# Two cross-attention layers and an MLP: stages in another order, and exponentials per head on ScalarE

## The chip, the core and the metric

The kernel runs on one core of a Trainium2 chip. The metric is the time of one execution on the device in microseconds. TensorE multiplies matrices into PSUM, VectorE, ScalarE and GpSimd work on rows of 128 partitions, and SyncE (SP) issues DMAs. In the profile they are PE (weight loads: PEld), DVE, ACT, POOL and SP.

## The reference

Four sequences of 512 rows of width 512 go through two cross-attention layers of 16 heads of size 128 over a context of 64 rows, then through an MLP of inner width 2048. In each layer one learned key and value row (`bias_k`, `bias_v`) is added to the 64.

```python
def _cross_attention(q_in, kv_in, wq, bq, wk, bk, wv, bv, wo, bo, bias_k, bias_v):
    qh = (q_in @ wq + bq).reshape(b, q_len, H, K)
    kh = (kv_in @ wk + bk).reshape(b, t, H, K)
    vh = (kv_in @ wv + bv).reshape(b, t, H, K)
    kh = jnp.concatenate([kh, bias_k], axis=1)
    vh = jnp.concatenate([vh, bias_v], axis=1)
    weights = jax.nn.softmax(jnp.einsum('bqhk,bthk->bhqt', qh, kh) / scale, axis=-1)
    ctx = jnp.einsum('bhqt,bthk->bqhk', weights, vh).reshape(b, q_len, H * K)
    return ctx @ wo + bo
...
x = x + _cross_attention(_layer_norm(x, ln1), ctx_2048, ...)
x = x + _cross_attention(_layer_norm(x, ln2), ctx_2048, ...)
return x + gelu(_layer_norm(x, ln_mlp) @ w_fc1 + b_fc1) @ w_fc2 + b_fc2
```

## The kernel before

The rows are cut into T = 16 tiles of 128 rows, four per sequence. Since the context has only 64 rows, the weights are multiplied with it first. Precision comes from pairs of fp16 numbers: a value is scaled, rounded to fp16 (the high half, ScalarE or GpSimd), and the remainder is rounded again (the low half, VectorE). A product of two such pairs takes three matmuls.

A layer has these stages, which TensorE runs in this order:

- K: `kv_pair(l, 0, j)`, L966, keys of two heads from `wk` and the transposed context.
- M: `m_head(l, h)`, L978 and L986, for each head query weights times keys, in PSUM `pair0` or `pair1` by the head's parity. ScalarE (`m_head`, L549) makes the four high halves, VectorE (`m_lo`, L718) the low ones, and the next head of the parity waits for `s_mlo`. The scale of each group of eight heads (`m_scale`) needs a maximum over partitions that GpSimd gives (`all_max`, L391).
- V: `kv_pair(l, 1, j)`, values. Meanwhile VectorE takes maxima of the output weights and values (`magnitude`, L678) and of the MLP's weights (`look_mag`, L726, from blocks that ScalarE's queue loads in `look_at`). The first rows are normalised: `row_stats` and `norm_rows` on VectorE, `rstd_of` on GpSimd, `rows_hi` on ScalarE, `rows_lo` on GpSimd, and a transposing DMA (`turn_rows`) on SP's queue.
- Logits of tiles 0 and 1 (`logits`, L1023), then VW: `vw_pair`, L1004, values times output weights in six PSUM banks, two of which are `pair0` after tile 0's logits have left it. ScalarE makes high halves (`vw_hi`, L575), VectorE low halves (`vw_lo`, L749). The scale needs another `all_max`, behind which `tile_top(base)` stands. GpSimd sums the 16 weighted rows of `bias_v` (`crow_part`, L427 and L433), eight before the row statistics and eight after.
- Attention: for i = 2 to 15 TensorE runs `logits(i)` and `attend(i - 2)` (L1043), 24 matmuls each. Per tile, VectorE evicts the logits (L759), takes each head's maximum (L762), negates it (`ntop`, L765) and subtracts it from the tile (L768). ScalarE exponentiates the negated maxima (L581, the learned row's share) and the tile in one pass (L583). VectorE sums (`tile_sums`, L774 to L780), GpSimd multiplies by the reciprocal (`normalise`, L422), ScalarE rounds (`probs_hi`, L589), VectorE makes the low half (`probs_lo`, L786), SP transposes both (`turn_hi`, `turn_lo`) for `attend`, and `tile_out` (L792) adds the result to x.

The MLP runs over four batches of four tiles: `fc1` (L1058), GELU on ScalarE (L654), high half on GpSimd (L513), low half on VectorE (L936), `fc2` (L1073). Weights become fp16 pairs block by block (`w_hi` on GpSimd, `w_lo` on VectorE) during the first batch. Its rows (`MLP0` onward) are normalised with the buffers `xh` and `xs` of the attention tiles, the first four in tiles 13 to 15 of layer 1. Each engine runs its own list in order, written out by hand, with semaphores between them.

## Time and profile before

| | |
|---|---|
| median of three runs | 1017.58 us (1015.65 to 1018.79) |
| profiled execution, time | 1017.91 us |
| profiled execution, span of the core | 1016.1 us |
| PE busy | 927.8 us (91%) |
| DVE busy | 655.1 us (64%) |
| POOL busy | 403.1 us (40%) |
| ACT busy | 280.2 us (28%) |
| mean granted clock of TensorE | 0.973 of full speed |

The span runs from the first to the last instruction, and the time has some 1.8 us more around it. A busy share is an average over stages with different limits, and a busy TensorE may run at half its clock, so the rows below cut the span into stages.

### The profile page before, as it was taken

To read this page: it belongs to the slowest core of one execution; us is meant where nothing else is said; L and a number is where in the kernel's file an instruction comes from. 1 tells how busy PE (TensorE), PEld (TensorE's weight loads), DVE (VectorE), ACT (ScalarE), POOL (GpSimd) and SP (SyncE) were. 2 spreads that over 40 slices of the span, in tenths; PEclk is the share of its full clock that TensorE was granted. 3 is DMA by queue.
4 is the path that set the end of the run, shared out by engine and by line. 5 is a ranking of instruction groups with operands and counts; after the bars stand their busy time and mean duration, and the time that the engine had idled before them with its cause. 6 is when DMAs were issued, how large, how long until landed. Compare 5 with 4: busy or idle time off the path is not lost.

```text
span 1016.1 us, 11644 instructions
## 1 busy us (share of the span) xinstructions
PE 927.8 (91%) x4164; PEld 479.2 (47%) x4164; DVE 655.1 (64%) x1019; ACT 280.2 (28%) x500; POOL 403.1 (40%) x431
## 2 busy tenths in 40 slices
PE   7988948999999989957999998469999999999998
PEld 6767612444445767812444443124444444444443
DVE  5865768898986877849798986666853334333112
ACT  1472136222322166216322222201111121111111
POOL 0140722444451051342354455576853443433111
PEclk9999979999999999979999999779999999999999
DMA  9736302344877523502235465530011002001001
GB/s 330 284 125 228 84 10 39 59 80 82 179 164 218 177 94 113 146 0 42 42 73 98 80 155 145 150 98 11 11 28 46 11 11 63 11 11 52 1 1 41
DMA packets 147068, 91.29 MB, mean 90 GB/s; under 512 B 120386, under 2 KB 120514, under 8 KB 145988
## 3 DMA queue, kind: packets, MB, share of 16 engines
q1 hardware_dynamic: 142404, 82.17, 31.5%
q10 hardware_dynamic: 4608, 8.39, 2.6%
q8 instruction: 33, 0.54, 0.2%
q14 instruction: 23, 0.19, 0.1%
HBM read 56.99 MB, written 4.19 MB: 60 GB/s over the span
## 4 chain that ended last, share of the span: by engine, by line
PE 58%; issue 12%; POOL 11%; DVE 11%; DMA 4%; ACT 3%; SPq 0%; DVEq 0%; POOLq 0%; ACTq 0%
PE pair L1023 13%; PE acc L1043 13%; PE kvp L1058 12%; PE pair L1073 11%; PE pair L986 3%; DMA ls<-w_dram 3%; PE kvp L966 3%; DVE mreg L718 2%; POOL crow L433 2%; ACT mreg L549 2%; POOL mreg L440 1%; DVE vreg L749 1%; POOL x L417 1%; POOL ph L427 1%; PE pair L1004 1%
## 5 line engine op out<-in xcount | busy, mean ns | idle before, releaser
L936 DVE SCALAR_TENSOR_TENSOR qk_bias<-qk_bias,up 128x512 f16<-128x512 f32 x64 | 78.3, 1223 | 195.6 <-POOL qk_bias L513 195.6
L1073 PE MATMUL pair<-mreg,qk_bias 128*128 128x512 f16 x768 | 178.7, 383 | 7.8 <-DVE qk_bias L936 7.8
L1023 PE MATMUL pair<-mreg,hT 128*128 128x512 f16 x768 | 170.6, 379 | 1.1 <-issue 1.1
L1043 PE MATMUL acc<-vreg,pt_hi 128*128 128x512 f16 x512 | 120.4, 390 | 17.0 <-DMA pt_hi<-ph 17.0
L1058 PE MATMUL kvp<-mreg,vreg 128*128 128x512 f16 x576 | 131.7, 379 | 0.0
L1073 PEld LDWEIGHTS pair<-mreg,qk_bias 128*128 128x128 f16 x768 | 74.8, 99 | 102.1 <-DVE qk_bias L936 12.8
L1023 PEld LDWEIGHTS pair<-mreg,hT 128*128 128x128 f16 x768 | 75.0, 98 | 92.7 <-issue 2.7
L417 POOL TENSOR_TENSOR x<-x,crow 128x512 f32<-128x512 f32 x48 | 63.1, 1323 | 133.3 <-DVE xh L742 113.4
L654 ACT ACTIVATE qk_bias<-kvp,vec,dn_f 128x512 f32<-128x512 f32 x64 | 49.7, 777 | 225.2 <-PE kvp L1058 224.7
L513 POOL TENSOR_SCALAR qk_bias<-qk_bias,up 128x512 f16<-128x512 f32 x64 | 46.6, 728 | 161.9 <-ACT qk_bias L654 161.4
L1043 PEld LDWEIGHTS acc<-vreg,pt_hi 128*128 128x128 f16 x512 | 50.9, 100 | 81.9 <-DMA pt_hi<-ph 19.0
L1058 PEld LDWEIGHTS kvp<-mreg,vreg 128*128 128x128 f16 x576 | 56.4, 98 | 67.9
L402 POOL TENSOR_TENSOR xs<-xh,xs 128x512 f16<-128x512 f32 x48 | 56.7, 1182 | 75.6 <-ACT xs L569 75.6
L422 POOL TENSOR_TENSOR ls<-ls,tot 128x1024 f32<-128x1024 f32 x32 | 60.9, 1903 | 39.1 <-DVE tot L780 39.1
L986 PE MATMUL pair<-mreg,vreg 128*128 128x256 f32 x256 | 62.0, 385 | 12.5 <-DVE mreg L718 12.5
L589 ACT ACTIVATE ph<-ls 128x1024 f16<-128x1024 f32 x32 | 33.9, 1058 | 140.5 <-POOL ls L422 140.5
L718 DVE SCALAR_TENSOR_TENSOR mreg<-pair,msc,mreg 128x256 f16<-128x256 f32 x128 | 52.9, 477 | 26.1 <-ACT mreg L549 26.1
L966 PE MATMUL kvp<-ls,mreg 128*128 128x256 f32 x256 | 58.8, 393 | 6.9 <-DMA mreg<-weights_dram 6.8
L569 ACT ACTIVATE xs<-xh 128x512 f16<-128x512 f32 x48 | 30.2, 629 | 122.1 <-POOL xh L409 81.0
L759 DVE SCALAR_TENSOR_TENSOR ls<-pair,dn_l,qk_bias 128x512 f32<-128x512 f32 x64 | 44.9, 715 | 27.5 <-PE pair L1023 27.3
L966 PE MATMUL kvp<-ls,vreg 128*128 128x256 f32 x256 | 57.7, 387 | 4.1 <-ACT vreg L535 4.0
L1043 PE MATMUL acc<-vreg,pt_lo 128*128 128x512 f16 x256 | 60.5, 379 | 0.0
(91 smaller groups left out, 1221.4 us busy)
## 6 DMA issues: line engine op xcount, KB each, us to landing
vreg<-weights_dram SPq DMA_DIRECT2D x48, 512.0 KB, 5.7
mreg<-weights_dram SPq DMA_DIRECT2D x16, 512.0 KB, 5.5
ls<-w_dram ACTq DMA_DIRECT2D x32, 256.0 KB, 3.0
x<-x_dram SPq DMA_DIRECT2D x4, 1024.0 KB, 12.0
vreg<-w_dram SPq DMA_DIRECT2D x4, 1024.0 KB, 5.4
mreg<-w_dram SPq DMA_DIRECT2D x4, 1024.0 KB, 8.1
y_dram<-x SPq DMA_DIRECT2D x16, 256.0 KB, 2.1
ls<-ctxT_dram SPq DMA_DIRECT2D x2, 512.0 KB, 4.0
```

The source lines that it names most:

```text
L402: g.tensor_tensor(xs[:, 1], xh[:], xs[:, 0], ALU.subtract).then_inc(s_xlo, 1)
L417: g.tensor_tensor(x[:, n % T, :], x[:, n % T, :], crow[:], ALU.add).then_inc(s_xc, 1)
L422: g.tensor_tensor(v, v, tot[:, n % 2, :].unsqueeze(2).to_broadcast([P, H, S]), ALU.mult).then_inc(s_prob, 1)
L654: a.activation(g32[:, f % 2], kvp[f % 2][:], ACT.Gelu, scale=dn_f[:, 0:1], bias=vec[:, o:o + 1]).then_inc(s_gelu, 1)
L718: last = v.scalar_tensor_tensor(m16[:, h, :, c, 1, :], pairs[h % 2][:, c * BS:(c + 1) * BS].rearrange("p (b s) -> p b s", b=B), msc[:, h / ...
L936: v.scalar_tensor_tensor(gh[:, f % 2, 1], g32[:, f % 2], up[:, UP_G:UP_G + 1], gh[:, f % 2, 0], ALU.mult, ALU.subtract).then_inc(s_g, 1)
L966: last = t_.matmul(kvp[j % 2][:, hh * BS:(hh + 1) * BS], w[:, c * P:(c + 1) * P], cT[:, c, :], start=(c == 0), stop=(c == C - 1))
L986: last = t_.matmul(pairs[h % 2][:, c * BS:(c + 1) * BS], wqv_at(h)[:, c * P:(c + 1) * P], k_at(h), start=True, stop=True)
L1023: last = t_.matmul(pairs[slot][:, grp * BLK:(grp + 1) * BLK], hT[:, slot, half * C + c, :], m16[:, grp * GH:(grp + 1) * GH, b, c, mhalf, : ...
L1043: last = t_.matmul(acc[slot][:], pt_lo[:, j, :] if half else pt_hi[:, slot, j, :], v16[:, b, j, vhalf], start=(j == 0 and half + vhalf == ...
L1058: last = t_.matmul(kvp[f % 2][:], w[:, whalf, c * P:(c + 1) * P], rows[:, :, half * C + c, :], start=(c == 0 and whalf + half == 0), stop= ...
L1073: last = t_.matmul(pairs[q // 2][:, (q % 2) * BLK:(q % 2 + 1) * BLK], gh[:, f % 2, half, q * P:(q + 1) * P], w[:, whalf], start=(f == 0 an ...
```

## The change

The kernel keeps its arithmetic except for one rounding step of the softmax: instead of VectorE's subtraction of the maximum and one exponential over the tile, ScalarE runs 16 exponentials of 128x64 per tile with the head's negated maximum as bias. The rest changes order and owners:

- M: semaphores count half heads, so VectorE, and TensorE's next head of the parity, go on after two of four parts. The second `m_scale` moves into the loop over heads.
- The `look` blocks are loaded from SP's queue, eight of their reductions in M and eight in V. Row statistics in V come one step later.
- All 16 `crow_part` stand ahead of the row statistics on GpSimd. `tile_top(base)` stands ahead of the wait for the maximum.
- MLP rows get statistics, buffers and semaphores of their own (`stats_mlp`, `norm_mlp`, `rstd_mlp`, `affine_mlp`, `hi_mlp`, `lo_mlp`, `turn_mlp`); those of the first batch run in tiles 6 to 14 of layer 1, two tiles for each.
- `w_hi` moves to ScalarE, with the first three blocks of W1 ahead of those of W2. Of the four loads of W2 one goes ahead of the last transposes, three behind.
- In the MLP `fc1` runs one step ahead across batches.

```diff
+            def load_look(l, n):
+                if FC * l + n >= 2:
+                    sp.wait_ge(s_lookmag, FC * l + n - 1)
+                at = (l * FC + n) * BLK
+                sp.dma_start(look[:, n % 2], w12_d[:, at:at + BLK]).then_inc(s_look[n % 2], 16)
...
+                load_look(l, 0)
+                load_look(l, 1)
                 for j in range(J):
                     load_wv(l, j)
-                if l == 0:
-                    for b in range(1, B):
-                        load_x(b)
+                    load_look(l, j + 2)
+                for n in range(J + 2, FC):
+                    load_look(l, n)
...
+                        if n == 1:
+                            turn_hi(base + T - 1)
+                            turn_lo(base + T - 1)
                         at = W2_AT + n * WB
                         src = w12_d[:, FC * BLK + n * WB * BLK:FC * BLK + (n + 1) * WB * BLK]
                         sp.dma_start(mblk[:, at:at + WB, :].rearrange("p k n -> p (k n)"), src).then_inc(s_w2[n], 16)
-                    turn_hi(base + T - 1)
-                    turn_lo(base + T - 1)
...
-                for h in range(GH):
+                for h in range(H):
                     crow_part(l, h)
                 rstd_of(base)
                 rows_lo(base)
                 rstd_of(base + 1)
                 rows_lo(base + 1)
                 rstd_of(base + 2)
-                for h in range(GH, H):
-                    crow_part(l, h)
                 all_max(4 + 3 * l, gm_layer(l) + 4, 3)
...
+                    if late and i % 2 == 0 and q > 0:
+                        lo_mlp(q - 1)
                     normalise(base + i)
-            for k in range(1, 2 * MLP_AHEAD):
-                w_hi(k)
-            for q in range(TPB):
-                add_crow(MLP0 + q)
+                    if late and q < TPB:
+                        if i % 2 == 0:
+                            rstd_mlp(q)
+                        else:
+                            affine_mlp(q)
...
+                    if more and f % 3 == 1:
+                        affine_mlp(m)
+                    if b == 0 and 8 <= f < 12:
+                        add_crow_mlp(f - 8)
+                    if b + 1 < B and f >= 12:
+                        add_crow_mlp(TPB * (b + 1) + f - 12)
...
+                    if c % 2:
+                        last.then_inc(s_mhi, 1)
...
+            def w_hi(k):
+                landed, src, dst, col = w_block(k)
+                act.wait_ge(landed, 16)
+                if k == 0:
+                    act.wait_ge(s_mxlo, TPB)
+                    turned_m(act, TPB - 1)
+                _, second, f = w_order[k]
+                if f >= 2:
+                    act.wait_ge(s_wlo, (w2_no if second else w1_no)(f - 2) + 1)
+                a.activation(dst[:, 0], src, ACT.Copy, scale=up[:, col:col + 1]).then_inc(s_whi, 1)
...
-                act.wait_ge(s_sub, n + 1)
-                a.activation(ls[:, slot], ls[:, slot], ACT.Exp).then_inc(s_exp, 1)
+                for h in range(H):
+                    at = slice(h * S, (h + 1) * S)
+                    last = a.activation(ls[:, slot, at], ls[:, slot, at], ACT.Exp, bias=ntop[:, slot, h:h + 1])
+                last.then_inc(s_exp, 1)
...
+                rows_hi(base + 2)
                 exps(base)
-                rows_hi(base + 2)
                 act.wait_ge(s_vwsc, l + 1)
                 act.wait_ge(s_csum, H * (l + 1))
                 vw_hi(l, 0)
                 vw_hi(l, 1)
+                probs_hi(base)
+                vw_hi(l, 2)
                 exps(base + 1)
-                vw_hi(l, 2)
-                probs_hi(base)
+                vw_hi(l, 3)
                 rows_hi(base + 3)
-                for j in range(3, J):
+                for j in range(4, J):
                     vw_hi(l, j)
...
+                            for k in range(MLP_AHEAD):
+                                w_hi(k)
                 probs_hi(base + T - 1)
 
+            for k in range(MLP_AHEAD, 2 * MLP_AHEAD):
+                w_hi(k)
...
-                dve.wait_ge(s_mhi, n + 1)
                 for c in range(C):
+                    dve.wait_ge(s_mhi, 2 * n + c // 2 + 1)
                     last = v.scalar_tensor_tensor(m16[:, h, :, c, 1, :],
                                                   pairs[h % 2][:, c * BS:(c + 1) * BS].rearrange("p (b s) -> p b s", b=B),
                                                   msc[:, h // GH, c:c + 1], m16[:, h, :, c, 0, :],
                                                   ALU.mult, ALU.subtract)
-                last.then_inc(s_mlo, 1)
+                    if c % 2:
+                        last.then_inc(s_mlo, 1)
...
-                dve.wait_ge(s_ntop, n + 1)
-                heads = ls[:, slot].rearrange("p (h s) -> p h s", h=H)
-                v.tensor_tensor(heads, heads, ntop[:, slot].unsqueeze(2).to_broadcast([P, H, S]),
-                                ALU.add).then_inc(s_sub, 1)
...
-                    if j == J // 2:
+                    if j == J - 2:
                         m_scale(l, 0)
                 m_max(l, 1)
-                m_scale(l, 1)
                 for h in range(H):
+                    if h == GH - 2:
+                        m_scale(l, 1)
                     m_lo(l, h)
-                    if h % 4 == 3:
-                        look_mag(l, h // 4)
+                    if h % 2:
+                        look_mag(l, h // 2)
...
+                    if j < J // 2:
+                        look_mag(l, J + 2 * j)
+                        look_mag(l, J + 2 * j + 1)
...
+                tile_top(base)
                 dve.wait_ge(s_gm, 4 + 3 * l)
                 link(v.tensor_scalar(bound[:, 0:1], gm[:, at:at + 1], gm[:, at + 1:at + 2], float(K), ALU.mult, ALU.mult))
                 power(bound[:, 0:1], UP_VW)
                 v.tensor_scalar(dn_vw[:], dn[:, UP_VW:UP_VW + 1], 1.0 / TOP, None, ALU.mult).then_inc(s_vwsc, 1)
                 dve.wait_ge(s_vwsc, l + 1)
 
-                tile_top(base)
                 vw_lo(l, 0)
                 tile_sums(base)
+                vw_lo(l, 1)
                 tile_top(base + 1)
-                vw_lo(l, 1)
                 vw_lo(l, 2)
...
+                    if late and q < TPB:
+                        if i % 2 == 0:
+                            stats_mlp(q)
+                        else:
+                            norm_mlp(q)
...
+            w_lo(0)
             w_lo(1)
-            tile_out(MLP0 - 2)
-            for k in range(2, 2 * MLP_AHEAD):
+            w_lo(2)
+            probs_lo(ATT - 1)
+            tile_out(ATT - 2)
+            for k in range(MLP_AHEAD, 2 * MLP_AHEAD):
                 w_lo(k)
-            tile_out(MLP0 - 1)
+            tile_out(ATT - 1)
...
-                if h >= 2:
-                    pe.wait_ge(s_mlo, n - 1)
-                elif l:
+                pe.wait_ge(s_wq[h // 2], 16 * (l + 1))
+                if h < 2 and l:
                     pe.wait_ge(s_ls, 2 * T * l)
-                pe.wait_ge(s_wq[h // 2], 16 * (l + 1))
                 for c in range(C):
+                    if h >= 2:
+                        pe.wait_ge(s_mlo, 2 * (n - 2) + c // 2 + 1)
                     last = t_.matmul(pairs[h % 2][:, c * BS:(c + 1) * BS], wqv_at(h)[:, c * P:(c + 1) * P], k_at(h),
                                      start=True, stop=True)
...
-            for b in range(B):
-                if b:
-                    fc1(b, 0)
-                    fc1(b, 1)
-                    fc2(b, 0)
-                for f in range(1, FC):
-                    if f + 1 < FC:
-                        fc1(b, f + 1)
-                    fc2(b, f)
+            for n in range(1, B * FC):
+                if n + 1 < B * FC:
+                    fc1((n + 1) // FC, (n + 1) % FC)
+                fc2(n // FC, n % FC)
```

VectorE and GpSimd where the V stage ends, in either layer. VectorE before, from row statistics to the subtraction of tile 0 (L864 waits for the maximum):

```order
L736 BN_AGGR mv<-stats 128x2
L864 TENSOR_SCALAR bound<-gm 128x1
L670 TENSOR_SCALAR dn<-bound 128x1
L671 TENSOR_SCALAR dn<-dn 128x1
L672 RECIPROCAL up<-dn 128x1
L673 TENSOR_SCALAR up<-up 128x1
L674 TENSOR_SCALAR dn<-dn 128x1
L866 TENSOR_SCALAR dn_vw<-dn 128x1
L759 SCALAR_TENSOR_TENSOR ls<-pair,dn_l,qk_bias 128x512 x2
L762 TENSOR_REDUCE top<-ls 128x16
L765 TENSOR_SCALAR ntop<-top 128x16
L768 TENSOR_TENSOR ls<-ls,ntop 128x1024
```

The same place in the changed kernel (L909 waits for the maximum):

```order
L768 BN_AGGR mv<-stats 128x2
L806 SCALAR_TENSOR_TENSOR ls<-pair,dn_l,qk_bias 128x512 x2
L809 TENSOR_REDUCE top<-ls 128x16
L812 TENSOR_SCALAR ntop<-top 128x16
L909 TENSOR_SCALAR bound<-gm 128x1
L701 TENSOR_SCALAR dn<-bound 128x1
L702 TENSOR_SCALAR dn<-dn 128x1
L703 RECIPROCAL up<-dn 128x1
L704 TENSOR_SCALAR up<-up 128x1
L705 TENSOR_SCALAR dn<-dn 128x1
L911 TENSOR_SCALAR dn_vw<-dn 128x1
L796 SCALAR_TENSOR_TENSOR vreg<-kvp,up,vreg 128x512 x2
```

The eviction and maxima of tile 0 moved ahead of the wait, and the subtraction is gone. What GpSimd runs ahead of that maximum before, from the third `rstd_of` on:

```order
L398 TENSOR_TENSOR rstd<-ve,neg_half 128x1
L427 TENSOR_SCALAR ph<-vreg,vec 128x512
L433 TENSOR_TENSOR crow<-crow,ph 128x512
...
L427 TENSOR_SCALAR ph<-vreg,vec 128x512
L433 TENSOR_TENSOR crow<-crow,ph 128x512
L391 ISA
L391 ISA gm<-lm 128x3
```

And in the changed kernel, from its last `crow_part` on:

```order
L480 TENSOR_TENSOR crow<-crow,ph 128x512
L430 TENSOR_SCALAR ve<-mv 128x1
L433 TENSOR_TENSOR rstd<-ve,neg_half 128x1
L437 TENSOR_TENSOR xs<-xh,xs 128x512
L430 TENSOR_SCALAR ve<-mv 128x1
L433 TENSOR_TENSOR rstd<-ve,neg_half 128x1
L437 TENSOR_TENSOR xs<-xh,xs 128x512
L430 TENSOR_SCALAR ve<-mv 128x1
L433 TENSOR_TENSOR rstd<-ve,neg_half 128x1
L426 ISA
L426 ISA gm<-lm 128x3
```

Eight steps of the bias-row sum moved from between the statistics and the maximum to ahead of both. ScalarE in one attention tile of layer 0, and up to the next tile's first pass, before:

```order
L589 ACTIVATE ph<-ls 128x1024
L581 ACTIVATE etop<-ntop 128x16
L583 ACTIVATE ls<-ls 128x1024
L569 ACTIVATE xs<-xh 128x512
L589 ACTIVATE ph<-ls 128x1024
```

In the changed kernel:

```order
L626 ACTIVATE ph<-ls 128x1024
L616 ACTIVATE etop<-ntop 128x16
L619 ACTIVATE ls<-ls,ntop 128x64 x16
L585 ACTIVATE xs<-xh 128x512
L626 ACTIVATE ph<-ls 128x1024
```

The order stayed, and one instruction became 16. SP's queue from attention to the MLP before (L285, L291 transposes of probabilities, L279 of MLP rows, L370 loads of W2):

```order
L279 DMA_TRANSPOSE vreg<-xs 128x8x128 x2
L343 DMA crow<-rows_dram 128x512
L285 DMA_TRANSPOSE pt_hi<-ph 128x8x128
L291 DMA_TRANSPOSE pt_lo<-ph 128x8x128
L279 DMA_TRANSPOSE vreg<-xs 128x8x128
L370 DMA mreg<-w12_dram 128x2048 x4
L285 DMA_TRANSPOSE pt_hi<-ph 128x8x128
L291 DMA_TRANSPOSE pt_lo<-ph 128x8x128
```

In the changed kernel (L315, L321, L309 and L407 in the same sense, L375 a load of W1):

```order
L309 DMA_TRANSPOSE vreg<-vreg 128x8x128
L375 DMA vreg<-w12_dram 128x2048
L315 DMA_TRANSPOSE pt_hi<-ph 128x8x128
L321 DMA_TRANSPOSE pt_lo<-ph 128x8x128
L379 DMA crow<-rows_dram 128x512
L407 DMA mreg<-w12_dram 128x2048
L315 DMA_TRANSPOSE pt_hi<-ph 128x8x128
L321 DMA_TRANSPOSE pt_lo<-ph 128x8x128
L407 DMA mreg<-w12_dram 128x2048 x3
```

Three of the four loads moved behind the last transposes, and no transpose of MLP rows of this batch is left there.

## Rows read from the trace of the kernel before

**Rows 1.** Stages: length; busy us of PE, PEld, DVE, ACT, POOL; granted clock; DMA.

```profile
37.30:79.80 42.50, 36.41 (x161) 29.31 (x160) 29.16 (x75) 28.77 (x78) 15.90 (x17) 1.00 0.43 139
79.80:113.60 33.80, 29.73 (x129) 25.10 (x129) 22.99 (x38) 8.48 (x20) 6.64 (x11) 0.95 0.67 218
113.60:174.00 60.40, 43.58 (x179) 14.37 (x178) 42.62 (x71) 24.37 (x41) 21.75 (x23) 0.89 0.12 24
174.00:357.40 183.40, 183.27 (x848) 94.75 (x849) 154.59 (x244) 47.54 (x71) 69.36 (x66) 1.00 0.58 134
...
400.30:427.90 27.60, 27.60 (x130) 24.20 (x129) 22.74 (x38) 8.48 (x20) 6.96 (x11) 1.00 0.52 153
...
629.60:687.10 57.50, 34.21 (x121) 13.30 (x121) 34.75 (x39) 8.63 (x11) 36.91 (x35) 0.79 0.41 118
687.10:1016.10 329.00, 322.39 (x1489) 144.73 (x1487) 129.31 (x133) 54.83 (x73) 135.32 (x152) 1.00 0.09 23
```

**Rows 2.** Chain of work that ended last: start, length, what (attention, layer 0).

```profile
184.53 5.18 PE pair L1023 x24
```

**Rows 3.** Timeline of PE, layer 0: start, length, instructions [idle before <-releaser].

```profile
54.45 1.99 PE L986 MATMUL pair<-mreg,vreg 128*128 128x256 f32 x8 [0.76 <-DVE mreg L718]
...
101.57 12.23 PE L966 MATMUL kvp<-ls,vreg 128*128 128x256 f32 x48 [4.02 <-ACT vreg L535]
...
137.03 3.68 PE L1004 MATMUL pair<-vreg 128*64 128x512 f32 x8 [9.28 <-DVE ls L759]
```

**Rows 4.** Timeline of DVE, layer 1, from the V stage's end.

```profile
434.34 0.16 DVE L860 TENSOR_REDUCE lm<-mw 128x1 f32<-128x16 f32 x1
...
448.16 0.21 DVE L864 TENSOR_SCALAR bound<-gm 128x1 f32<-128x1 f32 x1 [11.42 <-POOL gm L391]
...
449.54 1.41 DVE L759 SCALAR_TENSOR_TENSOR ls<-pair,dn_l,qk_bias 128x512 f32<-128x512 f32 x2
...
455.89 1.41 DVE L749 SCALAR_TENSOR_TENSOR vreg<-kvp,up,vreg 128x512 f16<-128x512 f32 x2 [2.22 <-ACT vreg L575]
```

**Rows 5.** Timeline of POOL at the same place.

```profile
447.74 0.39 POOL L391 PARTITION_ALL_REDUCE gm<-lm  x1 [5.86 <-issue]
```

**Rows 6.** Timeline of PE from attention to the MLP.

```profile
648.26 6.57 PE L1043 MATMUL acc<-vreg,pt_hi 128*128 128x512 f16 x16 [11.61 <-DMA pt_hi<-ph]
...
667.36 5.31 PE L1043 MATMUL acc<-vreg,pt_hi 128*128 128x512 f16 x16 [2.39 <-DMA pt_hi<-ph]
...
678.98 5.30 PE L1073 MATMUL pair<-mreg,qk_bias 128*128 128x512 f16 x12 [4.58 <-DVE qk_bias L936]
```

**Rows 7.** Groups by line and form: busy us, mean ns of one, idle before.

```profile
L422 POOL TENSOR_TENSOR ls<-ls,tot 128x1024 f32<-128x1024 f32 x32 | 60.9, 1903 | 39.1 <-DVE tot L780 39.1
...
L549 ACT ACTIVATE mreg<-pair,msc 128x256 f16<-128x256 f32 x128 | 50.2, 475 | 27.8 <-PE pair L986 27.8
...
L583 ACT ACTIVATE ls<-ls 128x1024 f32<-128x1024 f32 x32 | 33.8, 1057 | 30.8 <-DVE ls L768 30.6
```

**Rows 8.** Timeline of ACT in the M stage of layer 1.

```profile
395.12 1.57 ACT L549 ACTIVATE mreg<-pair,msc 128x256 f16<-128x256 f32 x4 [0.31 <-PE pair L986]
```

**Rows 9.** Timeline of DVE, one attention tile of layer 0 and the next.

```profile
233.43 1.23 DVE L768 TENSOR_TENSOR ls<-ls,ntop 128x1024 f32<-128x1024 f32 x1
...
237.65 1.21 DVE L774 TENSOR_REDUCE tot<-ls 128x16 f32<-128x1024 f32 x1
...
239.87 0.66 DVE L759 SCALAR_TENSOR_TENSOR ls<-pair,dn_l,qk_bias 128x512 f32<-128x512 f32 x1
241.54 0.75 DVE L759 SCALAR_TENSOR_TENSOR ls<-pair,dn_l,qk_bias 128x512 f32<-128x512 f32 x1 [1.01 <-PE pair L1023]
```

**Rows 10.** Timeline of SP's queue from attention to the MLP.

```profile
644.91 1.23 SPq L285 DMA_TRANSPOSE pt_hi<-ph  x1
...
653.26 2.22 SPq L370 DMA_DIRECT2D mreg<-w_dram  x4
657.22 4.07 SPq L285 DMA_TRANSPOSE pt_hi<-ph  x1
```

273 lines of the change are left out of this document (129 added, 144 removed).

## The prediction

> **What bounds the kernel now.** I read the span cut by stage first, then what ended TensorE's idle time inside each stage. [Rows 1] is that cut. In the attention stage of the first layer TensorE is busy for 183.27 of 183.40 us, and its 24 matmuls of one `logits` or one `attend` take 5.18 us [rows 2], so there it alone sets the time and no other engine's saving counts. Other stages are not full. Their price is the stage's length less what TensorE needs at the pace it holds where it is full: 27.60 us for 128 fp32 passes of 256 columns, or 0.216 us each, in the V stage of layer 1 [rows 1], and 0.216 us for each fp16 matmul of 512 columns [rows 2].
>
> - M stage (`m_head`): 160 passes need 34.5 us, it lasts 42.5 [rows 1]: 8 us lost, in both layers alike. The loop over a PSUM pair waits for VectorE [rows 3].
> - V stage of layer 0: 33.8 against 27.6 in layer 1 [rows 1], of which 4.02 us is one wait for ScalarE [rows 3].
> - Logits of tiles 0 and 1, then the products of V and the output weights (VW stage): 10.4 + 27.6 + 1.1 = 39 us needed, 60.4 taken [rows 1], in both layers. TensorE waits 9.28 us for the eviction of tile 0's logits [rows 3]. VectorE has not begun it, since it waits 11.42 us for a maximum over partitions [rows 4], and GpSimd gives that only after eight more steps of the bias-row sum and a switch of 5.86 us [rows 5]. The granted clock of this stretch is 0.89: part of it ran at the lower level, 1.2 GHz.
> - From attention to the MLP (tail): after the last `logits` TensorE has five groups of 5.18 us, 25.9 us, and takes 57.5 at a clock of 0.79 [rows 1]. Four waits stand there: 11.61, 2.39 and 4.58 us in [rows 6], and one of the kind between.
> - MLP: 124 half groups of 2.59 and 4 us of output, 325.2, in 329.0 [rows 1]: 3.8 us lost, mostly where one batch follows another.
>
> **The change part by part.** Everything is counted against the profiled execution: span 1016.1 us, 1017.9 us in all, 0.3 above the median of 1017.6.
>
> *M stage.* Semaphores now count half heads. Before, a pair went through one matmul group (1.99 us, [rows 3]), four ScalarE passes (1.57, [rows 8]) and four VectorE passes in series. A loop of two heads takes 42.5/8 = 5.3 us, which leaves 1.7 for VectorE and the semaphores. Now VectorE starts after two ScalarE passes and the next head's matmul after two VectorE passes: two ScalarE passes overlapped are 0.84 (0.365 + 0.475, [rows 7, 8]), VectorE's two about as long, so with semaphores the loop is 2.0 + 1.9 = 3.9, below TensorE's 4.3 for two heads. ScalarE and VectorE then have some 1.8 and 1.9 us of work per head against TensorE's 2.16. The second scale, moved inside the loop, is a chain of ten small instructions like that between 448.16 and 449.54 [rows 4]: it stops VectorE for about 1.5 us once, and TensorE perhaps 1. I take 36.0 instead of 42.5, **-6.5 twice, -13** (bounds -8 and -15).
>
> *V stage of layer 0.* The `look` loads leave ScalarE's queue for SP's, so ScalarE no longer stands behind VectorE's reductions. SP now waits for these reductions ahead of the next V load and of the first row transposes; V loads land well ahead of use, and the rows are needed only at the stage's end. **-6** (bounds -3 and -6.2).
>
> *VW stage.* All 16 bias-row steps go ahead of GpSimd's row statistics: eight of them stood last in that wait, and all 16, at some 2 us each, fit beside the M stage (36 us), in whose window GpSimd is busy for 15.9 of 42.5 [rows 1]. The maximum is then ready a few us after the V stage, and `tile_top` no longer waits for it: the 11.42 us go [rows 4]. Two subtractions leave VectorE, 2 x 1.23 = 2.5. VectorE comes earlier into the stage, as four `look` reductions moved to the M stage: its maxima ended at 434.34, 6.4 after V's end at 427.9 [rows 4]; I count 1.5 of it. Sum 15.4. What is late next is VectorE's own work: the first low half at about 12 us after the V stage's end, then 32 low halves at 0.66 (two in 1.41, [rows 4]), one `tile_top`, two sums and the rows, 30.5, hence 42.5 at the least; with 1.5 of waits and 1.1 for the row product, 45 instead of 60.4. **-15.4 twice, -31** (bounds: 8 and 17 for each).
>
> *Exponentials.* One pass of 128x1024 at 1.06 us [rows 7] becomes 16 of 128x64 with a pointer operand each. No row has that form. Nearest is the pass of 128x256 with one pointer operand: 475 ns alone, four in 1.57 us, so one starts 0.365 after the other [rows 7, 8]. From 475 at 256 to 1057 at 1024 the slope is 0.76 ns per element, so 192 elements fewer leave 0.22 us. Bounds: 0.20, and 0.33 without any overlap. I take 0.22, the row that runs in series as these do: 3.5 us, 2.5 more than now. VectorE loses its subtraction of 1.23 and its wait, so the chain of a tile grows by about 1.3. Is there room? Negated maxima are ready at 233.43, the sums take 239.87 - 237.65 = 2.2, and the first half of the next tile's eviction 0.66 before its second half may start at 241.54 [rows 9]. The sums may thus start at 238.7, which is 5.2 us after the maxima; etop and semaphores take 0.3, so up to 0.31 us per exponential TensorE does not notice. The other loop, sums, GpSimd's product of 1.90, ScalarE's probabilities of 1.06, exponentials, closes at the same point. At 0.22 **nothing in attention**; at 0.33, 0.3 us in each of 28 tiles, 9 us (bounds 0 and +9). The cover is TensorE's 10.36 us per tile.
>
> The rows so far say that a short pass costs 0.22. The Trainium skill ("ScalarE: Activation LUTs", *What ACT_TABLE_LOAD costs*) charges this change for its pointer: a pass with a pointer bias takes 280 ns and 0.833 per element, and neighbours overlap by 93. That is an estimate of 0.24 per head and 3.84 us per tile; the sum by it would be up to 2 us later, where the VW stage and the tail see it. Its formula gives 493 ns at 256 elements, the trace has 475, so I keep to the trace.
>
> *Tail.* MLP statistics and normalisations of the first batch move into tiles 6 to 14 of attention, with buffers of their own. Per tile that puts up to 0.9 us on VectorE, which idles over 1.6, and up to 2.9 on GpSimd, which is busy for 69 of 183 us there [rows 1]. One of the four loads of W2 goes ahead of the last transposes instead of four: before, all four went into SP's queue at 653.26, the transpose behind them at 657.22, and the last `attend` started at 667.36, 10 us later; with nothing in front (issue 644.91, `attend` 648.26) it is 3.4 [rows 6, 10]. From the end of the last `logits`: maxima 2.2 (from the second eviction's start, [rows 9]), exponentials 5.9, sums 8.1, product and probabilities 11.1, transposes 3.4, so tile 15 is ready at 14.5; TensorE is busy with two `attend` and two `fc1` until 15.5. Then `attend` until 20.7. The first `fc2` needs the last eviction, row statistics and the low half of GELU, in this order on VectorE. Before, that path cost a wait of 4.58 [rows 6], with GpSimd's statistics and high half inside it; both are now ahead of it, and I take 2.9. With up to 1.5 for a 1 MB load ahead of tile 14's transposes and up to 1.7 for a lower clock after the wait: 6 us lost instead of 31.6. **-26** (bounds -16 and -29). The high halves of weights that ScalarE takes over are two passes of some 0.6 (half the size of [rows 7]'s 1.06) per 5.18 us, in which it does little else: its 54.8 us in the MLP's 329 [rows 1].
>
> *MLP.* `fc1` of the next batch now runs ahead of the last `fc2` of this one; the low half behind the batch's output rows still waits some 0.9. **-1** (0 to -3).
>
> Sum: -13 - 6 - 31 - 26 - 1 + 0 = -77. 1017.9 - 77 = **941 us**.
>
> **The rivals.**
>
> *The VW stage keeps half its loss.* Speaks for it: ScalarE's exponentials stand ahead of its high halves in program order, VectorE still holds 30 us of work there, and a lower clock may return. Against it: the largest wait had one cause and that moves. Each layer then gives 8 instead of 15.4: **956 us**.
>
> *Exponentials bind attention*, at 0.33 and without overlap: +9 there and 1 or 2 in the VW stage: **951 us**. Against it: every series of ScalarE passes in the trace overlaps.
>
> *The tail stays*, because a 1 MB load still sits ahead of a transpose, and VectorE reaches the first low halves late: 14 instead of 26, **953 us**.
>
> *Slower than before.* The same loop of sums, product, probabilities and exponentials, priced so high that it eats all 77: 77/28 = 2.75 us per tile beyond the 5.0 that have room, so 7.75/16 = 0.48 us for one exponential. That is a 128x256 pass without overlap [rows 7]; from there on the kernel is slower: at 0.52 **1035 us**. Four in 1.57 [rows 8] speak against it.
>
> **How the numbers follow.** Forecast 0.63, VW rival 0.15, tail rival 0.08, exponentials 0.07, slower 0.03, more saved than I count (VW and M stages at their lower bounds, 930) 0.04. The range reaches from 928 to 960, over the three nearer rivals; beyond it lie two of them together, and the slower one. A measurement of this kernel tells 0.3%, about 3 us, from no change: faster 0.95, within it 0.02, slower 0.03.
>
> **What would show it.** Right: attention still at 5.18 us per group with no TensorE wait; M stages near 36; from V's end to the third `logits` near 45; the first `fc2` some 24 to 27 us after the last `logits`; 16 exponentials in 3.3 to 4 us. Wrong: a wait of TensorE for `hT` or `pt_hi` in attention, exponentials 0.3 us apart or more, a clock below 1.00 in the VW stage.

## The result and the profile after

The changed kernel takes 940.64 us (median of four runs, 938.30 to 941.91) beside 1017.17 us for the kernel before on the same chip: a ratio of 0.9245, 95% interval 0.9221 to 0.9268. The profiled execution took 938.30 us with a span of 936.5, so 79.6 us of span are gone. The forecast was 941 us.

The span by stage, in the columns of [rows 1] (length; busy us of PE, PEld, DVE, ACT, POOL; granted clock; DMA). The order is M, V, VW, attention and the next K stage, M, V, VW, attention, tail, MLP:

```profile
36.33:72.19 35.86, 34.80 (x162) 30.24 (x161) 32.58 (x81) 28.78 (x78) 24.46 (x27) 1.00 0.59 202
72.19:99.81 27.62, 27.62 (x129) 24.23 (x128) 24.19 (x38) 8.59 (x20) 11.59 (x15) 1.00 0.50 144
99.81:144.03 44.22, 40.02 (x179) 13.76 (x178) 34.39 (x63) 30.07 (x71) 8.04 (x9) 1.00 0.33 88
144.03:327.68 183.65, 183.30 (x849) 94.77 (x850) 136.18 (x230) 84.98 (x281) 69.67 (x66) 1.00 0.57 137
327.68:363.51 35.83, 34.77 (x162) 30.32 (x160) 32.45 (x81) 28.78 (x78) 24.40 (x27) 1.00 0.39 134
363.51:391.14 27.63, 27.63 (x130) 24.23 (x129) 24.21 (x38) 8.61 (x20) 11.59 (x15) 1.00 0.44 131
391.14:435.35 44.21, 40.01 (x179) 13.74 (x178) 34.40 (x63) 30.06 (x71) 8.03 (x9) 1.00 0.13 24
435.35:575.21 139.86, 139.86 (x648) 63.38 (x649) 110.89 (x174) 74.94 (x252) 84.48 (x83) 1.00 0.52 105
575.21:608.18 32.97, 27.74 (x121) 11.98 (x120) 21.61 (x26) 15.84 (x33) 8.96 (x9) 0.95 0.67 204
608.18:936.50 328.32, 321.79 (x1489) 145.17 (x1487) 114.06 (x133) 68.61 (x95) 117.69 (x134) 1.00 0.09 23
```

Read beside [rows 1]: M gives 6.6 and 7.1 us, the V stage of layer 0 6.2, the VW stages 16.2 and 16.0, the tail 24.5. The clock is 1.00 in every stage but the tail. In attention ScalarE's busy time has nearly doubled (47.54 to 84.98) and VectorE's has fallen (154.59 to 136.18), yet TensorE has no new wait there but one of 0.3 us for a load of the context.

One attention tile on ScalarE (timeline: start, length, instructions, idle before and what ended it), which answers to [rows 9]:

```profile
191.38 1.06 ACT L626 ACTIVATE ph<-ls 128x1024 f16<-128x1024 f32 x1 [3.56 <-POOL ls L469]
193.10 0.22 ACT L616 ACTIVATE etop<-ntop 128x16 f32<-128x16 f32 x1 [0.66 <-DVE ntop L812]
193.22 3.92 ACT L619 ACTIVATE ls<-ls,ntop 128x64 f32<-128x64 f32 x16
```

Sixteen exponentials take 3.92 us. The profile's group for L619 has 512 of them at a mean of 333 ns, so neighbours overlap, and one starts 0.2385 us after the other. VectorE sees this as a wait ahead of its sums and still has time left ahead of the next eviction:

```profile
197.17 1.22 DVE L817 TENSOR_REDUCE tot<-ls 128x16 f32<-128x1024 f32 x1 [0.39 <-ACT ls L619]
...
201.21 0.75 DVE L806 SCALAR_TENSOR_TENSOR ls<-pair,dn_l,qk_bias 128x512 f32<-128x512 f32 x1 [1.43 <-PE pair L1064]
```

In the tail, three timelines: TensorE, which answers to the last row of [rows 6], then VectorE and GpSimd in front of the first `fc2`.

```profile
601.50 4.26 PE L1114 MATMUL pair<-mreg,qk_bias 128*128 128x512 f16 x12 [4.59 <-DVE qk_bias L977]
...
608.18 2.75 PE L1114 MATMUL pair<-mreg,qk_bias 128*128 128x512 f16 x12
```

```profile
596.95 0.75 DVE L835 SCALAR_TENSOR_TENSOR x<-acc,dn_vw,x 128x512 f32<-128x512 f32 x1 [4.74 <-PE acc L1084]
597.61 0.68 DVE L779 BATCH_NORM_STATS2 stats_m<-x 128x6 f32<-128x512 f32 x1
598.33 0.18 DVE L781 BATCH_NORM_AGGREGATE mv_m<-stats_m 128x2 f32<-128x6 f32 x1
600.26 1.18 DVE L977 SCALAR_TENSOR_TENSOR qk_bias<-qk_bias,up 128x512 f16<-128x512 f32 x1 [1.75 <-POOL qk_bias L542]
```

```profile
598.61 0.19 POOL L441 TENSOR_SCALAR ve_m<-mv_m 128x1 f32<-128x1 f32 x1 [12.82 <-DVE mv_m L781]
598.88 0.55 POOL L443 TENSOR_TENSOR rstd_m<-ve_m,neg_half 128x1 f32<-128x1 f32 x1
599.53 1.37 POOL L542 TENSOR_SCALAR qk_bias<-qk_bias,up 128x512 f16<-128x512 f32 x2
```

GpSimd idles for 12.82 us in front of the row statistics of a tile of the next batch, which wait for VectorE, which waits for the last `attend`. Only behind them comes the high half of GELU, though GELU itself ended at 593.4. TensorE waits 4.59 us, and the `fc2` behind that takes 4.26 us for 12 matmuls that later take 2.75: with a granted clock of 0.72 between 600 and 606 us, it runs partly at the lower level, 1.2 GHz.

### The profile page after: what moved, and what is told of

The parts are those of the page before. It is cut to its first block, busy times and chain, and to the rows that moved or that the text cites. A ratio compares the mean times of both kernels' runs of the same rounds, so it can differ in the third digit from the quotient of the medians.

```text
span 936.5 us, 12061 instructions
## 1 busy us (share of the span) xinstructions
PE 907.2 (97%) x4164; PEld 477.6 (51%) x4164; DVE 589.9 (63%) x987; ACT 386.4 (41%) x1012; POOL 370.5 (40%) x399
## 4 chain that ended last, share of the span: by engine, by line
PE 89%; DVE 6%; DMA 1%; issue 1%; ACT 1%; POOL 1%; SPq 0%; DVEq 0%; POOLq 0%
PE pair L1114 17%; PE pair L1064 17%; PE kvp L1099 17%; PE acc L1084 16%; PE kvp L1007 12%; PE pair L1027 5%; DVE vreg L796 2%; PE acc L1019 1%; PE kvp L1045 1%; PE pair L1045 1%; PE acc L1045 1%; DVE tot L817 1%; DVE x L991 1%; DVE mreg L749 1%; DMA mreg<-weights_dram 1%
## 5 line engine op out<-in xcount | busy, mean ns | idle before, releaser
L977 DVE SCALAR_TENSOR_TENSOR qk_bias<-qk_bias,up 128x512 f16<-128x512 f32 x64 | 72.3, 1129 | 205.7 <-POOL qk_bias L542 205.7
L619 ACT ACTIVATE ls<-ls,ntop 128x64 f32<-128x64 f32 x512 | 125.2, 333 | 0.0
L1084 PE MATMUL acc<-vreg,pt_hi 128*128 128x512 f16 x512 | 115.7, 379 | 0.6 <-DMA pt_hi<-ph 0.6
L459 POOL TENSOR_TENSOR x<-x,crow 128x512 f32<-128x512 f32 x32 | 40.3, 1268 | 99.8 <-DVE xh L774 79.8
L437 POOL TENSOR_TENSOR xs<-xh,xs 128x512 f16<-128x512 f32 x32 | 37.3, 1166 | 75.5 <-ACT xs L585 61.4
L1007 PEld LDWEIGHTS kvp<-ls,mreg 128*128 128x128 f32 x256 | 49.9, 196 | 14.7 <-issue 6.6
```

Source lines behind the costliest of these rows:

```text
L619: last = a.activation(ls[:, slot, at], ls[:, slot, at], ACT.Exp, bias=ntop[:, slot, h:h + 1])
L977: v.scalar_tensor_tensor(gh[:, f % 2, 1], g32[:, f % 2], up[:, UP_G:UP_G + 1], gh[:, f % 2, 0], ALU.mult, ALU.subtract).then_inc(s_g, 1)
L1007: last = t_.matmul(kvp[j % 2][:, hh * BS:(hh + 1) * BS], w[:, c * P:(c + 1) * P], cT[:, c, :], start=(c == 0), stop=(c == C - 1))
L1084: last = t_.matmul(acc[slot][:], pt_lo[:, j, :] if half else pt_hi[:, slot, j, :], v16[:, b, j, vhalf], start=(j == 0 and half + vhalf == ...
```

## The experiments

Every run is compared with the kernel before on the same chip (ratio 0.9245 for the changed kernel). Stage lengths are differences of starts on TensorE in the profiled execution.

### The exponentials

**Exponentials put back** (`sub_back`).

```diff
-                for h in range(H):
-                    at = slice(h * S, (h + 1) * S)
-                    last = a.activation(ls[:, slot, at], ls[:, slot, at], ACT.Exp, bias=ntop[:, slot, h:h + 1])
-                last.then_inc(s_exp, 1)
+                act.wait_ge(s_sub, n + 1)
+                a.activation(ls[:, slot], ls[:, slot], ACT.Exp).then_inc(s_exp, 1)
...
+                heads = ls[:, slot].rearrange("p (h s) -> p h s", h=H)
+                v.tensor_tensor(heads, heads, ntop[:, slot].unsqueeze(2).to_broadcast([P, H, S]),
+                                ALU.add).then_inc(s_sub, 1)
```

> The changed kernel with the exponentials put back: VectorE subtracts the maxima and ScalarE takes one pass of 128x1024; the rearrangement stays. Theory (the whole gain is the rearrangement, the per-head exponentials are paid for out of time that TensorE doesn't see): attention stays at 5.18 us per group; in the VW stage VectorE has 2 x 1.23 us more and ScalarE 5 us less, so each layer's VW stage is 0 to 3 us longer; in the tail the chain from maxima to sums is 1.6 us shorter. Together 938 to 946 us. Rival A (taking the subtraction from VectorE is what lets the new order run, part of the gain comes from there): 950 us or more. Rival B (the 16 short passes cost time): 935 us or less.

943.69 us, ratio 0.9271 (0.9248 to 0.9294). Attention is as before, and each VW stage lasts 45.5 us, 1.27 more. The tail is 2.6 us longer, where 1.6 shorter was expected: TensorE waits 2.2 us for `pt_hi` there instead of 0.6, and the first `fc2` takes 5.30 us instead of 4.26, with a granted clock of 0.62 between 606 and 612 us. The rearrangement alone gives nearly all of the gain; what the exponentials add is at the edge of what the intervals resolve.

**Exponentials alone, in the kernel before** (`exp_only`): the same edit the other way round, in the old order.

> The kernel before with the per-head exponentials alone, nothing rearranged. Theory: attention is unchanged (5.18 us per group); the VW stage starts with VectorE's eviction, and behind it ScalarE's exponentials of tile 0 take 2.6 us more in front of its first high halves while VectorE saves 1.23, so a loss of 0 to 2 us per layer, and the tail 1.3 us longer: 1015 to 1023 us, no gain of its own. Rival A (a gain of its own from the freed VectorE time): 1010 us or less. Rival B (the short passes bind in attention): 1026 us or more.

1020.52 us, ratio 1.0018 (1.0004 to 1.0031): no gain of their own. The VW stages are 61.8 and 63.5 us (60.4 and 60.2 before), the tail is 3.1 shorter, where 1.3 longer was expected; why, no run shows. As a part of the change the exponentials are worth nothing without the new order.

**How much room is left** (`split4`, `split16`): 4 or all 16 heads in two passes of 128x32 (the edit for 16).

```diff
                 for h in range(H):
...
+                    parts = 2 if h < 16 else 1
+                    w = S // parts
+                    for p in range(parts):
+                        at = slice(h * S + p * w, h * S + (p + 1) * w)
...
```

> The changed kernel with the exponentials of 4 of the 16 heads cut in two, so 20 short passes for a tile instead of 16. Spacing of the 64-element passes was 0.2385 us in the changed kernel; four more passes add some 0.8 to 0.9 us to a tile's chain. In the trace of the changed kernel ScalarE's probabilities end 1.18 us before the next exponentials begin, and VectorE waits 1.43 us for the second half of the logits in each tile, so the room left is 1.2 to 1.4 us. Theory (room): attention unchanged, 941 to 945 us, the extra seen only in the VW stages and the tail. Rival (no room is left; VectorE's wait of 0.39 us for ScalarE at the sums says that ScalarE binds already): 0.85 x 28 = 24 us more, 965 us.

> The changed kernel with the exponentials of all 16 heads cut in two: 32 passes of 128x32 for a tile. At 0.21 to 0.24 us each, 3.0 to 3.8 us are added to a tile's chain. Theory (the loop of maxima, exponentials, sums, product and probabilities closes once the room of 1.2 to 1.4 us is used up): 1.7 to 2.6 us more in each of some 28 tiles, 48 to 73 us, and 3 to 10 us in the VW stages and the tail: 992 to 1024 us, with TensorE waiting in every attention group pair. That is also the test of the price of the rival that ends slower than before: at 0.44 to 0.47 us per head the whole gain should be nearly gone. Rival (two buffers for a tile decouple the loop, only ScalarE's busy time counts, which with 10 us per 10.36 would still fit): 955 us or less.

Four more passes: 942.03 us, 0.9254 (0.9239 to 0.9268); attention 183.7 as before, each VW stage 0.5 longer. A tile's exponentials take 0.74 us more, and ScalarE's pause between its probabilities and the next tile's exponentials, 1.30 us in most tiles of the changed kernel, is shorter by just that. Here is its longest part, the wait for the negated maxima, in the changed kernel and in this run:

```profile
224.18 0.22 ACT L616 ACTIVATE etop<-ntop 128x16 f32<-128x16 f32 x1 [1.18 <-DVE ntop L812]
224.30 3.91 ACT L619 ACTIVATE ls<-ls,ntop 128x64 f32<-128x64 f32 x16
```

```profile
235.65 0.21 ACT L616 ACTIVATE etop<-ntop 128x16 f32<-128x16 f32 x1 [0.44 <-DVE ntop L815]
235.77 4.65 ACT L622 ACTIVATE ls<-ls,ntop 128x32 f32<-128x32 f32 x20
```

Sixteen more: 1006.10 us, 0.9883 (0.9860 to 0.9906); attention loses 27.3 and 22.2 us, 1.77 for each of 28 tiles. ScalarE in that run, two tiles:

```profile
194.71 1.06 ACT L629 ACTIVATE ph<-ls 128x1024 f16<-128x1024 f32 x1 [3.56 <-POOL ls L469]
195.68 0.20 ACT L616 ACTIVATE etop<-ntop 128x16 f32<-128x16 f32 x1
195.78 6.88 ACT L622 ACTIVATE ls<-ls,ntop 128x32 f32<-128x32 f32 x32
...
206.75 1.06 ACT L629 ACTIVATE ph<-ls 128x1024 f16<-128x1024 f32 x1 [3.57 <-POOL ls L469]
```

A tile takes 206.75 - 194.71 = 12.04 us instead of 10.36: 1.68 more for 6.88 - 3.92 = 2.96 us of added passes. So the room was 1.3 us, the pause that the changed kernel's trace shows. The loop that closes is sums, GpSimd's product, probabilities, exponentials: ScalarE goes from the probabilities to the next exponentials without a pause. TensorE sees it as a wait for a transfer (next row: waits between 143 and 330 us of that run, in the first layer's attention; us in total, times, longest), since the row halves for the transposes stand behind the exponentials on ScalarE:

```profile
PE pair L1067 <- DMA hT<-xs: 15.7, 10, 4.6
```

At 6.88/16 = 0.43 us per head the kernel is 12 us faster than before. One more 0.01 us per head costs 0.16 x 28 = 4.5 us in attention alone, so it would be even at some 0.45 (an estimate). The rival that ends slower had the right loop and put its point at 0.48; it left out what VW and the tail lose as well (4.8 us per VW stage and 8.2 in the tail here).

### The VW stage

**GpSimd's order undone** (`crow_8_8`).

```diff
-                for h in range(H):
+                for h in range(GH):
                     crow_part(l, h)
...
                 rstd_of(base + 2)
+                for h in range(GH, H):
+                    crow_part(l, h)
                 all_max(4 + 3 * l, gm_layer(l) + 4, 3)
```

> The changed kernel with one thing undone: eight of GpSimd's sixteen bias-row steps go back behind its row statistics and in front of the maximum over partitions that the scale of the VW stage needs. In the changed kernel's trace GpSimd is done with the statistics at 96.6 us, the maximum comes at 103.2 and VectorE, having evicted tile 0's logits first, asks for it only at 107.3. Eight steps of 2.03 us put it at 119 instead: 15.7 later, some 12 of it seen by VectorE, and the first high half on ScalarE waits 9 us longer (120.5 instead of 111.5). Theory (GpSimd's order is the larger part of the VW gain): each VW stage 8 to 13 us longer than 44.2 (the upper end with the lower clock), 957 to 967 us in all. Rival (the eviction of tile 0 ahead of the maximum is what gave the gain, the late maximum is covered by it): 946 us or less.

960.60 us, 0.9450 (0.9436 to 0.9464); VW stages 54.6 us, 10.3 more each. VectorE evicts, then waits:

```profile
108.06 0.50 DVE L814 TENSOR_SCALAR ntop<-top 128x16 f32<-128x16 f32 x1
120.18 0.21 DVE L911 TENSOR_SCALAR bound<-gm 128x1 f32<-128x1 f32 x1 [11.62 <-POOL gm L426]
```

**VectorE's place undone** (`top_behind`) and **both** (`vw_both`).

```diff
-                tile_top(base)
                 dve.wait_ge(s_gm, 4 + 3 * l)
...
+                tile_top(base)
                 vw_lo(l, 0)
```

> The changed kernel with the other thing undone: VectorE's eviction and maxima of tile 0 go back behind the wait for the maximum over partitions and its power chain; GpSimd's order stays. In the changed kernel the maximum is there at about 103.6 us, when VectorE comes to the eviction at 103.1, and the second half of these logits is only there at 105.2. So theory (with GpSimd early, this place costs next to nothing): the eviction begins 1.5 to 2 us later, of which 1.4 is swallowed by the wait for the second half; each VW stage 0 to 1.5 us longer, 940 to 945 us. Rival (the place is what matters): 950 us or more.

> The changed kernel with both undone: eight bias-row steps back in front of the maximum, and VectorE's eviction of tile 0 back behind it. Theory (one late maximum, and behind it the whole chain of eviction, exponentials and first high half, as in the kernel before): the first high half comes 15 to 17 us later than in the changed kernel, the VW stage is 57 to 62 us long as it was before (60.4), and the time is 940.6 + 2 x (13 to 18) = 967 to 976 us: more than the two edits undone singly add up to, since each hides the other's cost only in part. Rival (the VW stage was shortened by other parts of the change too, the reductions moved to the M stage or the subtraction taken from VectorE): less than 50 us a stage, 952 us or below.

VectorE's place alone: 940.18 us, 0.9251 (0.9236 to 0.9267), VW stages unchanged at 44.2: it is worth nothing once the maximum is early. Both: 969.96 us, 0.9547 (0.9527 to 0.9567), VW stages 58.5 and 59.4, 14.3 and 15.1 more. Of the 16 us that a VW stage gave, these two edits are 14.7, GpSimd's order 10.3 of it by itself. Part of this is the clock: with both undone it is 0.88 and 0.86 in the VW stages, and TensorE is busy there for 43.7 and 45.0 us instead of 40.0 for the same work. `sub_back` adds 1.27 a stage, the subtraction less what ScalarE's 16 passes cost; together that makes 16.0, a sum that no single run tests.

**High halves ahead of the exponentials** (`vw_ahead`, in the kernel of `low_first` below).

```diff
-                exps(base)
                 act.wait_ge(s_vwsc, l + 1)
                 act.wait_ge(s_csum, H * (l + 1))
                 vw_hi(l, 0)
+                exps(base)
...
                 vw_lo(l, 0)
+                tile_top(base + 1)
                 tile_sums(base)
                 vw_lo(l, 1)
-                tile_top(base + 1)
```

> As the run with the low half of GELU first, and in the VW stage the first four high halves go ahead of tile 0's exponentials on ScalarE, and on VectorE the eviction of tile 1 ahead of tile 0's sums. In the changed kernel ScalarE idles from 103 to 107.4 us, the 16 exponentials end at 111.4, and only then comes the first high half, while the scale for it is there at 108.7; VectorE waits 3.60 and 1.67 us for these. Theory (the exponentials' real price is here, as they stand in front of the high halves): VectorE begins 2.8 us earlier, the VW stage falls from 44.2 to 40 to 42 us in each layer, TensorE's waits of 4.2 there to 1 or less: 922 to 929 us. Rival (VectorE's total work sets the stage, the wait moves to the sums): the stage stays at 43 us or more, 928 to 934 us.

937.30 us, 0.9224 (0.9208 to 0.9240): slower than the kernel it was made from, VW stages 47.8 and 47.0. My theory fell. In the changed kernel the exponentials end at 111.47 us and the first high half starts then, which looked like a queue. But TensorE does the logits of tiles 0 and 1 first and begins the first product at 110.27:

```profile
99.81 10.52 PE L1064 MATMUL pair<-mreg,hT 128*128 128x512 f16 x48
110.27 1.94 PE L1045 MATMUL kvp<-vreg 128*64 128x512 f32 x8
```

ScalarE's first high half had nothing to take earlier; its exponentials ran in a gap. Put behind the first products, they stop the next high halves, and TensorE waits for a free bank:

```profile
123.05 3.62 PE L1052 MATMUL pair<-vreg 128*64 128x512 f32 x8 [3.04 <-DVE vreg L796]
```

VectorE's new order may have its part in this: tile 1's eviction and maxima end only 0.23 us before the exponentials that the sums wait for, and neither of the two edits was tried alone.

### The M stage

**Whole heads handed over again** (`m_full`).

```diff
-                        pe.wait_ge(s_mlo, 2 * (n - 2) + c // 2 + 1)
+                        pe.wait_ge(s_mlo, 2 * (n - 1))
...
-                    dve.wait_ge(s_mhi, 2 * n + c // 2 + 1)
+                    dve.wait_ge(s_mhi, 2 * n + 2)
```

> The changed kernel with its half-head waits undone: TensorE waits for the whole pair of the head two before, and VectorE for all four of ScalarE's passes, while the semaphores are still counted per half. Theory (the two-pass handover is what filled the M stage): each M stage goes back from 35.8 to 42 to 44 us, 12 to 16 us in all, 953 to 957 us. Rival (the earlier scale and the moved reductions account for it): each M stage at 38 us or less, 945 us or below.

954.27 us, 0.9387 (0.9373 to 0.9401); M stages 42.8 and 43.4, as long as before (42.5 and 42.9). So the handover by halves accounts for all of the M stage's gain. TensorE's group for these matmuls in that run (busy us, mean ns, idle before) has 13.8 us of waits, where the changed kernel has 2.1:

```profile
L1027 PE MATMUL pair<-mreg,vreg 128*128 128x256 f32 x256 | 61.6, 383 | 13.8 <-DVE mreg L749 13.8
```

### The tail

**All W2 loads ahead of the last transposes** (`w2_first`).

```diff
-                        if n == 1:
-                            turn_hi(base + T - 1)
-                            turn_lo(base + T - 1)
...
+                    turn_hi(base + T - 1)
+                    turn_lo(base + T - 1)
```

> The changed kernel with one order on SP's queue undone: all four 1 MB loads of W2 go ahead of the last tile's two transposes, instead of one. In the changed kernel these transposes were issued at 586.9 and 588.2 us and landed 3.4 later, while the loads put in behind them landed at 594.8 to 599.8. Theory (a transpose waits behind the loads ahead of it): the transposes land some 4 to 6 us later, the last attend waits 3 to 5 us, and with the lower clock behind that wait the tail is 3 to 8 us longer: 944 to 949 us. Rival (the first fc2's wait of 4.59 us for VectorE swallows it, or transposes don't stand behind loads): 942 us or less.

948.69 us, 0.9336 (0.9319 to 0.9352): the tail is 9.5 us longer, more than the 3 to 8 expected. TensorE's waits for the transposed probabilities are 7.0 us in that run and 0.6 in the changed kernel, so a transpose does stand behind the loads ahead of it. The `attend` behind the longest wait takes 6.50 us for 16 matmuls instead of 3.62, which is most of the rest:

```profile
PE acc L1083 <- DMA pt_hi<-ph: 7.0, 2, 5.6
```

```profile
597.96 6.50 PE L1083 MATMUL acc<-vreg,pt_hi 128*128 128x512 f16 x16 [5.63 <-DMA pt_hi<-ph]
```

**GELU's high half ahead of the statistics on GpSimd** (`ghi_first`), **and its low half ahead on VectorE** (`low_first`).

```diff
-                    if more and f % 3 == 0:
-                        rstd_mlp(m)
...
                     g.tensor_scalar(gh[:, f % 2, 0], g32[:, f % 2], up[:, UP_G:UP_G + 1], 1.0,
                                     ALU.mult, ALU.mult).then_inc(s_ghi, 1)
+                    if more and f % 3 == 0:
+                        rstd_mlp(m)
```

```diff
+            gelu_lo(0)
             tile_out(ATT - 1)
...
+                    if f:
+                        gelu_lo(n)
                     if more and f % 3 == 0:
                         stats_mlp(m)
...
+                if b + 1 < B:
+                    gelu_lo(FC * (b + 1))
                 for q in range(TPB):
```

> The changed kernel with GpSimd's order turned round in the MLP: the high half of GELU goes ahead of the next batch's row statistics that stand in front of it (they wait for VectorE's statistics, which stand behind the eviction of the last attend); VectorE's order stays. In the changed kernel VectorE waits 1.75 us for that high half in front of the first fc2, and TensorE 4.59 there and 1.60 at each of two batch ends. Theory (GpSimd's statistics ahead of the high half are the part of the tail that the prediction missed): TensorE's 4.59 us falls to about 2.8, the predicted 2.9, and each 1.60 by 0.8 or more, with up to 1.7 us of lower clock behind the wait gone: 935.5 to 938.5 us. Rival (VectorE's own order decides, the high half is early enough): 940 us or more.

> As the run with GpSimd's high half first, and on VectorE the low half of GELU also goes ahead of the last attend's eviction in the tail, and ahead of a batch's output rows at each batch end; the next batch's statistics come behind it. GELU itself was ready at 593.4 us in the changed kernel, so both halves can be there by 595 and the attend ends at 596.9. Theory (what is left of the tail's loss is only order on GpSimd and VectorE): TensorE's waits for the low half of GELU (7.8 us in all) go to under 1, the lower clock of 1.7 us behind the wait goes too: 930 to 934 us. Rival (the next thing is late at once: W2 blocks or the eviction): 936 us or more.

High half first: 933.58 us, 0.9188 (0.9172 to 0.9204). High and low: **931.39 us, 0.9166 (0.9151 to 0.9182)**, faster than the changed kernel and than the high half alone. TensorE's wait for the low half, in the changed kernel, with the high half first, and with both:

```profile
PE pair L1114 <- DVE qk_bias L977: 7.8, 3, 4.6
```

```profile
PE pair L1114 <- DVE qk_bias L977: 2.3, 1, 2.3
```

```profile
PE pair L1121 <- DVE qk_bias L969: 1.0, 1, 1.0
```

The order on GpSimd was 5.5 of 7.8 us of waits, two batch ends of 1.60 among them, and the slow `fc2` behind the longest went with it: more than expected (935.5 to 938.5), since the two batch ends lost their waits entirely, where half of each was expected.

## Why the prediction came out as it did

- **M stage**, -13 forecast, -13.7 measured; `m_full` shows the mechanism.
- **V stage of layer 0**, -6 forecast, -6.2 measured. TensorE's wait of 4.02 us for ScalarE is gone and the clock is 1.00 instead of 0.95; no run took this part away alone.
- **VW**, -15.4 a layer forecast, -16.1 measured, clock 1.00 as written. The cause was right and the terms were sized wrongly. The late maximum was put at its wait, 11.42; undone with `tile_top`'s place it costs 14.7, and the sum had no term for the lower clock behind such a wait. The subtractions were put at 2.5, and 1.27 is shown. The 1.5 for VectorE's earlier arrival no run took away. The errors went against each other, which is luck. And that `tile_top` stands ahead of the wait is worth nothing by itself (`top_behind`).
- **Exponentials**, nothing in attention, and that held. The reason held too: room for up to 0.31 us per exponential was forecast, and 3.92 + 1.3 us for 16 is 0.33. But the size was off: "192 elements fewer leave 0.22 us" came from passes of 256, and 0.2385 was measured, 3.92 us a tile instead of 3.5. The slope did well (some 330 ns for one pass forecast, 333 measured). The overlap failed: passes of 256 overlap by 475 - 365 = 110 ns, these by 95. The Trainium skill ("ScalarE: Activation LUTs", *What ACT_TABLE_LOAD costs*) gives 280 + 0.833 x 64 = 333 ns and 93 of overlap, which these rows bear out; "so I keep to the trace" chose the worse estimate. It made no difference in attention, as 1.3 us of room was left.
- **Tail**, -26 forecast, -24.5 measured; the first `fc2` starts 26.3 us after the last `logits`, inside 24 to 27. Here a step failed: "with GpSimd's statistics and high half inside it; both are now ahead of it, and I take 2.9". The high half could be ahead by its data, but its engine's order still put the next batch's statistics in front, and these hang on the eviction: 4.59 was measured, as 4.58 before. `ghi_first` gives 2.3, near the 2.9. The order of GpSimd at the first step of the MLP loop stands in the changed kernel and would have told this. What hid part of the miss: the load ahead of tile 14's transposes was priced at up to 1.5, and the wait for them was 0.64. The lower clock cost 1.5, inside the 1.7 allowed.
- **What the tail's gain consists of** is shown in part: `w2_first` gives back 9.5 of the 24.5. For the rest, the MLP rows moved into tiles 6 to 14 and the high halves of the weights moved to ScalarE, there is only the trace of the kernel before, where VectorE waits for the statistics of an MLP row ahead of tile 14's sums, which the wait of 11.61 [rows 6] hangs on:

```profile
635.89 0.55 DVE L742 TENSOR_SCALAR xh<-x,mv,rstd 128x512 f32<-128x512 f32 x1 [4.71 <-POOL rstd L398]
```

- **MLP**, -1 forecast, -0.7 measured: two batch ends wait 1.60 each, where some 0.9 was forecast, for the same reason as in the tail; `ghi_first` takes both away.
- **Not counted**: the start is 1.0 us shorter, and attention of layer 1 1.6, where a wait of 1.4 for `pt_hi` is gone.

The total of -79.6 against -77 is close in part by luck: what was not counted gave 2.6, and the M and VW stages gave some 2 more than forecast, against 1.5 less from the tail. No rival came in. VW gave twice the 8 us of its rival, and the exponentials did not bind. The tail rival's mechanism is real, as `w2_first` shows at 9.5 us with all four loads ahead; with one ahead it did not bite.

## What to carry to other kernels

When work is ready early, look at what stands ahead of it in its engine's own program order, and follow that to its last dependency: here a statistic of a few elements for the next batch held the critical path for 4.59 us, and eight steps of a bias sum held a stage for 10.3. Before moving a pass forward because its engine idles, find out whether its input exists by then. For a loop with several engines, find the room by adding a known dose: 0.74 us more cost attention nothing, and of 2.96 us more all but 1.3 came out at the end of each tile.
